# Attention stage: transposing loads in four parts, and reciprocals of the softmax sums four steps later

**Profile.** One profiled execution on the slowest core, in us unless ns is written; L12 is line 12 of the kernel. 1 busy time (PEld: TensorE's weight loads), 2 busy tenths in 40 slices (PEclk: granted clock), 3 DMA queues, 4 the chain that ended last, 5 costly groups with the idle time before them and its releaser, 6 DMA issues.

```text
span 2821.6 us, 40621 instructions; the slowest of 8 cores (2791.9 to 2821.6 us)
## 1 busy us (share of the span) xinstructions
PE 2685.6 (95%) x12392; PEld 1130.0 (40%) x12640; DVE 1437.8 (51%) x2101; ACT 1323.4 (47%) x1955; POOL 424.4 (15%) x556
## 2 busy tenths in 40 slices
PE   7999999999999979999998989999999999999998
PEld 3444444444444323333333333333444444444443
DVE  2188558558557446453446553343364355355344
ACT  5163263363351425667873457887332532442440
POOL 2020010010010132221223322222000000000000
PEclk9999999999999989999999999999999999999999
DMA  9985575575665545352335352323832542543750
GB/s 175 194 298 152 151 213 153 150 220 146 157 183 157 148 116 160 102 158 79 109 120 162 119 174 65 106 91 121 268 127 82 179 138 81 170 149 84 200 165 38
DMA packets 240191, 413.39 MB, mean 147 GB/s; under 512 B 110128, under 2 KB 114256, under 8 KB 232816
## 3 DMA queue, kind: packets, MB, share of 16 engines
q1 hardware_dynamic: 200432, 276.90, 32.5%
q0 software_dynamic: 39552, 133.87, 17.5%
HBM read 328.39 MB, written 92.54 MB: 149 GB/s over the span
## 4 chain that ended last, share of the span: by engine, by line
PE 80%; DMA 9%; DVE 5%; issue 3%; ACT 2%; POOL 1%; DVEq 0%; SPq 0%; ACTq 0%; POOLq 0%
PE pw L426 22%; PE pw L944 16%; PE pw L667 13%; PE pw L1384 9%; PE pw L1293 5%; PE pw L1360 5%; PE pw L1302 3%; PE pw L1312 3%; PE pw L993 2%; PE pw L965 2%; DMA aden<-au 2%; DMA f1ring<-wfcb 2%; DMA den<-arcp 2%; PE pw L627 2%; DMA arb<-den 2%
## 5 line engine op out<-in xcount | busy, mean ns | idle before, releaser
L1453 ACT ACTIVATE ae<-pw,anegc 128x1024 bf16<-128x1024 f32 (+3 forms) x640 | 618.6, 986 | 338.8 <-PE pw L1360 231.5
L944 PE MATMUL pw<-f3lnt,f3wfc 128*128 128x512 bf16 x2007 | 442.3, 379 | 2.2
L667 PE MATMUL pw<-f1lnt,f1ring 128*128 128x512 bf16 x1614 | 361.0, 383 | 12.6 <-DMA f1ring<-wfcb 10.0
L1384 PE MATMUL pw<-ae,av 128*65 128x512 bf16 (+3 forms) x1280 | 346.8, 361 | 9.3 <-DVE ae L1592 8.9
L1015 ACT ACTIVATE f3r<-pw 128x512 f32<-128x512 f32 x256 | 152.8, 597 | 352.6 <-PE pw L944 352.2
L944 PEld LDWEIGHTS pw<-f3lnt,f3wfc 128*128 128x128 bf16 x2048 | 200.3, 98 | 241.9 <-issue 0.5
L696 ACT ACTIVATE f1r<-pw 128x512 f32<-128x512 f32 x256 | 152.9, 597 | 292.0 <-PE pw L667 260.9
L1293 PE MATMUL pw<-alnt,awqk 128*128 128x512 bf16 x981 | 259.9, 382 | 18.1 <-DVE ak L1522 5.5
L667 PEld LDWEIGHTS pw<-f1lnt,f1ring 128*128 128x128 bf16 x1648 | 162.0, 99 | 209.9 <-issue 20.5
L1360 PE MATMUL pw<-aq,ak 64*128 64x512 bf16 (+3 forms) x1280 | 230.6, 357 | 15.7 <-ACT ae L1453 6.3
L698 ACT ACTIVATE f1h<-f1r 128x512 bf16<-128x512 f32 x256 | 161.2, 629 | 23.7 <-ACT f1r L696 0.4
(11 more groups left out here) (156 smaller groups left out, 3034.8 us busy)
## 6 DMA issues: line engine op xcount, KB each, us to landing
f3wfc<-wfcb SPq DMA_DIRECT2D x112, 512.0 KB, 4.1
f1ring<-wfcb SPq DMA_DIRECT2D x192, 256.0 KB, 5.4
x<-f1xr POOLq DMA_DIRECT2D x32, 512.0 KB, 5.9
awqk<-wqb SPq DMA_DIRECT2D x64, 256.0 KB, 2.9
awqk<-wkb SPq DMA_DIRECT2D x64, 256.0 KB, 2.7
awb<-wvb SPq DMA_DIRECT2D x16, 1024.0 KB, 5.9
ax<-x SPq DMA_DIRECT2D x32, 512.0 KB, 4.2
arb<-den POOLq DMA_DIRECT2D x64, 256.0 KB, 3.7
```

The costliest lines, as they stand in the source:

```text
L667: x = pe.matmul(PB[fk % 4], w, lnt1(i)[:, dk * TOK:(dk + 1) * TOK], start=dk == 0, stop=dk == 7)
L944: x = pe.matmul(PB[fk % 4], w, t["lnt"][:, dk * TOK:(dk + 1) * TOK], start=dk == 0, stop=dk == 7)
L1384: x = pe.matmul(PB[4 + hh][0:65, u0:512], vt[:, (sc % 4) * 1040 + (2 * p + hh) * 65:(sc % 4) * 1040 + (2 * p + hh + 1) * 65], ae[n % 4][:, ...
L1453: a.activation(c3(ae[n % 4], 2)[:, :, u0:512], c3(PW[n % 2], 2)[:, :, u0:512], AF.Exp, bias=a_negc[w % 2][:, p:p + 1], scale=0.125).then_i ...
```

**Old kernel.**

| what | value |
| --- | --- |
| time, median of 3 runs | 2825.74 us (2819.86 to 3220.16) |
| span of the profiled execution, slowest core | 2821.6 us (cores 2791.9 to 2821.6) |
| PE busy | 2685.6 us, 95% |
| DVE busy | 1437.8 us, 51% |
| ACT busy | 1323.4 us, 47% |
| POOL busy | 424.4 us, 15% |
| PE busy, 1000 to 1050 us (window 0) | 42.46 of 50 us, granted clock 0.84 |
| PE busy, 1500 to 1550 us (window 4) | 39.49 of 50 us, granted clock 0.90 |
| PE busy, 1350 to 1400 us (window 3) | 49.20 of 50 us, granted clock 1.00 |
| chain of waits, 965 to 1060 us | DMA `arb` 27.3%, DMA `den` 22.8%, POOL products 13.5%, DMA `aden` 9.1%, PE projections 8.1% |

**Computes.**

```python
x = x + 0.5 * ffn(layernorm(x))      # relu squared, then 5 spiking steps
x = x + attn(layernorm(x))           # 16 heads of 64, causal
x = x + 0.5 * ffn(layernorm(x))

def attn(xn):
    q = einsum('bsd,hde->bhse', xn, W_q) + b_q      # k, v alike
    scores = where(causal, q @ k.T / sqrt(64), -inf)
    wv = (softmax(scores) @ v).reshape(B, S, 1024)
    return wv @ W_o.T + b_o
```

**Patch.** The load of `alnt` for window w + 2, one transposing DMA of 512 rows after the group ("k", 7), becomes four of 128 rows, issued after the groups ("k", 7), ("v", 0, 0), ("v", 1, 0) and ("v", 2, 0). The first two windows' loads become four parts each too, issued back to back. TensorE's wait counts four parts. In windows with w % 4 other than 0 the reciprocal of the pair before is taken at step 7 of a pair, not at step 3.

```diff
+    def alnt_part(sp, t, j):
+        sp.dma_start_transpose(out=c3(alnt[t % 2], 8)[:, :, j * 128:(j + 1) * 128],
+                               in_=d_xn1[t * TOK + j * 128:t * TOK + (j + 1) * 128, :]).then_inc(AS[f"lnt_in{t % 2}"], 16)
...
-            lnt_load(sp, t, d_xn1, alnt[t], AS[f"lnt_in{t}"])
+            for j in range(4):
+                alnt_part(sp, t, j)
...
-                    pe.wait_ge(AS[f"lnt_in{t % 2}"], 16 * (t // 2 + 1))
+                    pe.wait_ge(AS[f"lnt_in{t % 2}"], 64 * (t // 2 + 1))
...
-                if i == 3 and u:
+                if i == (7 if w % TB else 3) and u:
                     recip(u - 1)
...
-                    if GROUPS[k][1:3] == ("k", 7) and w + 2 < NT:
-                        lnt_load(sp, w + 2, d_xn1, alnt[w % 2], AS[f"lnt_in{w % 2}"])
+                    if w + 2 < NT and GROUPS[k][1:4] in (("k", 7, 0), ("v", 0, 0), ("v", 1, 0), ("v", 2, 0)):
+                        alnt_part(sp, w + 2, (("k", 7, 0), ("v", 0, 0), ("v", 1, 0), ("v", 2, 0)).index(GROUPS[k][1:4]))
```

**Forecast.** In attention TensorE was taken to bound most windows, and GpSimd's serial chain of softmax sums windows 0 and 4. Forecast: 2825.7 - 4 - 2 (loads) - 8 (reciprocals) = 2812 us, range 2794 to 2829.

**After the run.** Faster: a run takes 0.74% less time than it did.

The changed kernel takes 2802.62 us (median of 5 runs), 23.1 us less than the 2825.74 us before. The ratio is 0.9926, with a 95% interval of 0.9905 to 0.9947: 0.5 to 1.0% faster.

A forecast was written before the change was run, and what follows sets the result against it.

The forecast's parts named there:

- That the wait goes, and the product is still in time: Windows 1-3, 5-7: nearly all VectorE's standing goes; the reciprocal's chain ends some 10 us later, within the next pair's 13 us.
- A third of three groups of TensorE's waits for VectorE: Outside windows 0 and 4: a third of waits of 9.0, 8.9 and 6.9 us, 8 us, gained by later reciprocals.
- That most of the standing costs nothing: From window 1 on VectorE stands 118.0 us, but TensorE's largest waits for it are small, so most costs no time.
- Loads, 4 us in window 0 and 2 us in window 4: Windows beginning a batch item: four-part loads obstruct each broadcast for less time, giving back 4 us and 2 us.
- The 6.8 us read from window 0: Window 0: a broadcast issued 1.6 us behind the whole load held GpSimd 9.56 us, not 2.71; 6.8 us on the path.
- Slower, 2840 us: Windows 0 and 4: four parts, each near 4.6 us, meet three or four chain transfers, holding each up about 3 us.

**Why the prediction was right, and which term was mis-sized.**

The kernel went from 2825.74 to 2802.62 us, and 2812 us (2794 to 2829) had been forecast. The main cause is VectorE's wait for the sums of the softmax at the fourth step of a pair of heads, in the second window of 512 tokens of each batch item (windows 1 and 5 of 0 to 7). With the later reciprocals alone, attention shortened by 17.7 us (median of the cores, 1056.3 to 1038.6) and window 1 from 121.3 to 110.8 us; with the parts of the loads alone, by 4.6 us. With both it shortened by 24.3 us.

That the total came so near is partly luck. The forecast had 8 us from the reciprocals and 6 us from the loads in windows 0 and 4. In the changed kernel the six windows where the reciprocals move shortened by 25.6 us together, and windows 0 and 4 lengthened by 1.1 us together.

- **That the wait goes, and the product is still in time: right.** On the slowest core of each profile, from window 1 on, VectorE stood 118.0 us for the sums before and 27.2 us after. GpSimd took the wait over (87.9 us at the reciprocals), and neither VectorE nor TensorE waited for its products there.
- **A third of three groups of TensorE's waits for VectorE, 24.8 us over windows 1 to 7, as the gain of the later reciprocals: the step that failed.** It gave 8 us, without a reason for the third, and 17.7 us were measured. Those three groups, taken as the largest, hardly moved (21.3 us after). The largest in the same list, 9.1 us for the squares of q and k, was left out, and all such waits there came to 44.0 us. Most of the gain lay in windows 1 and 5. There TensorE's waits for VectorE, mean of the cores, were 10.6 and 9.1 us and fell to 3.6 and 3.7 us with the change; in the two windows together those for the squares fell from 5.3 to 0.1 us and those for the copies of k from 5.5 us to nothing. And the clock was not in the sum: on core 3 the 535 matmuls of window 1 took 111.64 us before, at a mean granted clock of 0.97 (two stretches of 3.4 us at 0.50, the lower level of 1.2 GHz, and 1.00 otherwise), and 107.37 us at 1.00 with the reciprocals later. Over window 1 the granted clock was 0.97 to 0.99 on the eight cores before, and 1.00 on all of them with the change.
- **That most of the standing costs nothing: right on the whole, wrong by window.** Worked out from the trace as means of the cores, VectorE stood 18.3 us in window 1 and 18.6 us in window 3 before. With the reciprocals later, window 1 lost 10.5 us and window 3 only 0.6. A pair has 16 steps in window 3 and eight in window 1, so VectorE has more time there to catch up; that this is the reason is argued and not shown.
- **Loads, 4 us in window 0 and 2 us in window 4: near in the sum by luck, wrong in the place.** The parts alone took 3.2 us off window 0 and 3.0 off window 5, which was not forecast, and added 3.2 us to window 4; the kernel's time did not change (2820.65 us, ratio 1.0, interval 0.9951 to 1.0049). The 6.8 us read from window 0 were those of the slowest core, whose window 0 lasted 91.9 us; the median core's was 83.7. In window 0 a broadcast was held up so only where it was issued 0.2 to 1.9 us behind the whole load, and in the profile of the kernel before that was so on three of the eight cores. In window 4 the later places cost the 3 us: with the whole change but the four parts issued back to back, window 4 was 96.3 us, not 99.1.
- **Slower, 2840 us, if the parts each hold up three or four transfers of the chain:** this did not come. In window 4 alone one broadcast and one load of sums landed late (the broadcast in 7.0 to 10.9 us, 5.1 to 5.8 before), and the window took 3 us longer. With the parts at their later places, two weight loads of 1 MB went out ahead of that broadcast as well; which of the two held it up is open.

Two runs show that it is the waiting and not the place of the reciprocal. With the reciprocals later and only VectorE's wait put back at the fourth step, the kernel took 2835.72 us and window 1 128.9 us. With the reciprocals of windows 1 to 3 and 5 to 7 left out and the sums stored at once, so that nothing is later and VectorE does not wait for them, window 1 took 109.5 us and the kernel 2799.13 us.

VectorE takes its instructions in program order: before, a copy of a finished projection that could have started stood behind a reciprocal that waited 5.87 us for its data, and TensorE idled 2.86 us behind that copy (core 3, window 1). The Trainium skill says under "PSUM — Partial Sum Buffer", Engine vs sequencer instructions, that the queues of ScalarE, VectorE and GpSimd are strictly first in, first out. The trace agrees with it by those 5.87 us. Under "DMA: Bandwidth & Descriptors", Rules for kernel authors, the Trainium skill advises to issue a DMA early, compute, and wait for it late. The change does this with the load of the sums, and the runs agree, with 17.7 us of attention.

Open: how much of window 0 the parts give from one execution to the next, as cores of one profile differ by up to 14 us there with the order in which the load and the broadcast happen to go out; and the last 2 us by which both parts together exceed their sum (24.3 against 17.7 + 4.6). With the later reciprocals alone window 5 took 113.5 us, and 111.1 with the whole change, but whether the whole load made the difference is not shown.

**What to carry to other kernels.**

A wait on an engine that works for others is priced by what stands behind it in the queue, not by its own length: look, window by window, whether the engine that sets the pace idles right after it, and add up all its small gaps there, not the largest groups of the whole run. Then move the waiting instruction to a place where nothing urgent follows it, as long as its consumer has slack (here GpSimd had it in windows of eight steps or more). Before a large load is cut to let small transfers past, look on every core which of them are issued just behind it: only those were held up by the whole load in window 0. If it is cut, it does not have to be spread as well: spreading brought a part, and the loads that stand behind it in its queue, beside a transfer that was on the path.

**What the runs showed of the hardware that was not expected.**

- The same 18 us of standing on VectorE cost 10.5 us in one window and 0.6 us in another.
- Some 8% of gaps on TensorE went with a granted clock of 0.97 and, with 2% of gaps, 1.00: on core 3 9.7 us of idle time in window 1 came with another 4.3 us of longer matmuls, from two stretches of 3.4 us at the lower level.
- A transposing load of 128 rows kept SyncE's queue for 1.27 and 1.22 us where it came alone (window 4, core 3), against 5.81 us for 512 rows (window 0, core 6).
- What a whole load did to a broadcast in window 0 hung on the order of issue: issued 0.2 to 1.9 us behind the load, it landed in 7.2 to 13.2 us (nine cores); issued 0.25 to 1.43 us ahead of it, in 3.5 to 4.9 us (20 cores); issued 0.88 to 0.98 us behind a part of 128 rows, in 4.1 to 4.7 us (three cores).
